# Reordered weight preparation, and the swapped keys' load moved to ScalarE's queue, in a fused attention and ternary feed-forward kernel

**Trace summary.** How to read it: one execution, slowest core, us unless ns; L and a number is a source line. 1 busy time by engine, 2 the same in 40 slices (tenths; PEclk the granted TensorE clock), 3 DMA queues, 4 the chain that set the end, 5 groups by cost and what they waited for, 6 DMA issues and landing times.

```text
span 1883.9 us, 41858 instructions
## 1 busy us (share of the span) xinstructions
PE 1820.1 (97%) x13875; PEld 681.7 (36%) x13875; DVE 1670.1 (89%) x4759; ACT 1591.1 (84%) x1924; POOL 536.8 (28%) x647
## 2 busy tenths in 40 slices
PE   6999999999789999999999999999999999999998
PEld 3556555555322323233232323323232322323223
DVE  5899999999789999999999999999999999999961
ACT  4676676675169999999999999999999999999994
POOL 1121121121244141523414152441415144141220
PEclk8999999999769999999999999999999999999999
DMA  5232333335422314041431414143141414324112
GB/s 185 68 106 84 90 104 89 89 100 123 103 63 46 58 24 65 22 73 25 78 54 49 65 45 84 32 83 53 50 65 45 79 35 84 53 50 65 36 36 81
DMA packets 160324, 129.01 MB, mean 68 GB/s; under 512 B 95344, under 2 KB 144752, under 8 KB 159768
## 3 DMA queue, kind: packets, MB, share of 16 engines
q1 hardware_dynamic: 159064, 126.84, 31.2%
q10 hardware_dynamic: 1088, 0.03, 0.0%
HBM read 74.60 MB, written 42.98 MB: 62 GB/s over the span
## 4 chain that ended last, share of the span: by engine, by line
PE 43%; ACT 15%; issue 8%; DVE 5%; DMA 1%; POOL 1%; SPq 1%; DVEq 0%; ACTq 0%; POOLq 0%
PE pv L1749 16%; ACT prob L1529 13%; PE sm L1711 10%; PE st L1734 10%; PE sm L1682 3%; PE st L1721 2%; DVE sm L1610 2%; ACT excess L1522 1%; DVE sm L1598 1%; PE sm L1675 1%; DVE pm L1615 1%; DMA scratch_i<-inverse 1%; DVE pm L1598 1%; DVE pm L1610 1%; ACT Y L1512 0%
## 5 line engine op out<-in xcount | busy, mean ns | idle before, releaser
L1529 ACT ACTIVATE prob<-st 128x1024 f32<-128x1024 f32 x1088 | 1048.1, 1028 | 53.6 <-PE st L1734 43.6
L1749 PE MATMUL pv<-prob,V 128*32 128x512 f32 (+3 forms) x5120 | 586.4, 539 | 0.3 <-ACT Y L1512 0.2
L1598 DVE CUSTOM_DVE_ANT_0 sm<-sm,mask 128x256 f32<-128x256 f32 (+3 forms) x1024 | 473.4, 520 | 32.0 <-PE sm L1711 27.3
L1711 PE MATMUL sm<-K,Q 48*128 48x512 f16 (+3 forms) x2112 | 479.7, 348 | 13.2 <-DVE pm L1598 5.5
L1734 PE MATMUL st<-Q,K 50*128 50x512 f16 (+3 forms) x2560 | 478.5, 352 | 9.8 <-ACT prob L1529 6.0
L1615 DVE TENSOR_REDUCE pm<-sm 128x1 f32<-128x512 f32 x640 | 412.0, 683 | 39.9 <-PE sm L1711 36.6
L1488 POOL TENSOR_SCALAR_AFFINE_SELECT prob<-prob 128x256 f32<-128x256 f32 (+1 forms) x448 | 191.4, 442 | 869.6 <-ACT prob L1529 860.5
L1610 DVE CUSTOM_DVE_ANT_0 sm<-sm,excess 128x512 f32<-128x512 f32 x448 | 301.2, 711 | 17.9 <-PE sm L1711 17.3
L1711 PEld LDWEIGHTS sm<-K,Q 48*128 48x128 f16 x2112 | 151.9, 95 | 327.9 <-DVE pm L1610 115.0
L1734 PEld LDWEIGHTS st<-Q,K 50*128 50x128 f16 x2560 | 125.7, 93 | 363.1 <-ACT prob L1529 265.2
L1522 ACT ACTIVATE excess<-st 128x1024 f32<-128x1024 f32 x218 | 220.4, 1024 | 8.7 <-DVE pm L1615 5.1
(11 more groups left out here) (201 smaller groups left out, 1899.4 us busy)
## 6 DMA issues: line engine op xcount, KB each, us to landing
Q<-scratch_q SPq DMA_DIRECT2D x102, 128.0 KB, 4.3
K<-scratch_k SPq DMA_DIRECT2D x102, 128.0 KB, 7.1
x<-in_x SPq DMA_DIRECT2D x16, 512.0 KB, 4.4
scratch_v<-Rt SPq DMA_DIRECT2D x64, 128.0 KB, 2.0
scratch_r<-Rt SPq DMA_DIRECT2D x16, 512.0 KB, 3.2
V_raw<-scratch_v SPq DMA_DIRECT2D x16, 512.0 KB, 10.1
Yc<-Y SPq DMA_DIRECT2D x124, 64.0 KB
spread<-scratch_i SPq DMA_DIRECT2D x124, 64.0 KB, 2.2
```

The costliest lines, as they stand in the source:

```text
L1529: act.activation(prob_of(quad, k)[:, :, :], st[number % ST][:, :, :], ACT.Exp).then_inc(exp_done, 1)
L1598: i = dve.tensor_tensor_reduce(x, x, mask[:, CH - block_width(t, k):], 1.0, -3e38, ALU.add, ALU.max, best(h, t, k))
L1711: i = pe.matmul(dst[:, at:at + width], lhsT=Q[slot][r, h // 2, t * P:(t + 1) * P], rhs=K[slot][r, h // 2, k * CH:k * CH + width], start=Tr ...
L1749: i = pe.matmul(pv[2 * DH * h:2 * DH * (h + 1), CH - width:CH], lhsT=V[quad % VSLOTS][:, j, h, :], rhs=prob_of(quad, u)[:, h % 2, at:at + ...
```

**Timings so far.**

| | before |
|---|---|
| median of 3 runs | 1885.85 us (1885.11 to 1886.77) |
| the profiled execution's own time | 1885.63 us |
| its span in the profile | 1883.9 us |
| mean granted TensorE clock | 0.982 |
| TensorE matmul busy | 1820.1 us (97%) |
| VectorE busy | 1670.1 us (89%) |
| ScalarE busy | 1591.1 us (84%) |
| GpSimd busy | 536.8 us (28%) |

**Task.**

```python
# attention: causal, 16 heads, DH = 16; latent width 64 per head
q_lat = (x @ Wq_down).reshape(b, t, H, L)          # k_lat, v_lat alike
q = jnp.concatenate([q_lat @ Wq_up_c, rope(q_lat @ Wq_up_e)], axis=-1)
k = jnp.concatenate([k_lat @ Wk_up_c, rope(k_lat @ Wk_up_e)], axis=-1)
v = v_lat @ Wv_up
att = softmax(where(causal, q @ k.T / sqrt(DH), -inf))
attention = (att @ v) @ Wc

# feed-forward: absmean(W) = sign(W) * min(round(|W| / (mean|W| + 1e-6)), 1)
h = gelu(xn @ absmean(W_fc).T)
h = layernorm(h, ln_w, ln_b)
ffn = h @ absmean(W_proj).T

out = x + attention(xn) + ffn
```

**Change tried.** In `make_weights` it reorders steps on VectorE, TensorE and ScalarE: the first ternary weight is made before the small up weights are spread; the fold of the first weight comes ahead of two small matmuls; the row of the scale's maxima is made later; the sums of absolute values go to another PSUM tile; the low halves of the normalised input are made earlier in VectorE's list; the column sums and their broadcast move ahead in TensorE's list, and the splits are interleaved with other steps. At the begin of `attention`, the constant rows (`ones`) are made and placed first, and the first load of `KC` is issued from ScalarE's queue instead of SyncE's.

```diff
@@ vector, make_weights
-                me.done(dve.tensor_scalar(thr[:, n:n + 1], sm[:, n:n + 1], 0.5 / (HID * C), 0.5 * W_EPS, ALU.mult, ALU.add))
+                me.done(dve.tensor_scalar(thr[:, n:n + 1], xp[:, n:n + 1], 0.5 / (HID * C), 0.5 * W_EPS, ALU.mult, ALU.add))
...
-            spread_up(0)
             threshold(0)
             ternary(0, fc, fneg, fter)
+            spread_up(0)
...
             max_diagonal(2, sm[0:2, P:2 * P], lrow, ldiag, s_ldiag)
+            low_x(0)
             dve.wait_ge(s_lall, 1)
...
+            low_x(1)
             row_max(0)
-            low_x(0)
             row_max(1)
             turned_max(0, 0, 2)
-            low_x(1)
+            dve.wait_ge(s_cs, 1)
+            dve.tensor_copy(csum[:, :, :], xp[0:2, :].rearrange("p (k c) -> p k c", k=2)).then_inc(s_csr, 1)
             reciprocals(0, 0, 2)
             dve.tensor_tensor(out=qkrec[:, :], in0=prec[:, 0:1], in1=prec[:, 1:2], op=ALU.mult).then_inc(s_qkrec, 1)
-            split((0, 1))
+            for m in range(2):
+                me.done(dve.tensor_scalar(highs[m], raws[m], prec[:, m:m + 1], None, ALU.mult))
             row_max(2)
-            turned_max(1, 2, 1)
-            dve.wait_ge(s_cs, 1)
-            dve.tensor_copy(csum[:, :, :], tp[1][0:2, :].rearrange("p (k c) -> p k c", k=2)).then_inc(s_csr, 1)
+            me.wait()
+            for m in range(2):
+                dve.scalar_tensor_tensor(out=lows[m], in0=raws[m], scalar=prec[:, m:m + 1], in1=highs[m], op0=ALU.mult, op1=ALU.subtract)
+                if m == 0:
+                    turned_max(1, 2, 1)
             reciprocals(1, 2, 1)
-            split((2,))
+            me.done(dve.tensor_scalar(highs[2], raws[2], prec[:, 2:3], None, ALU.mult))
             dve.wait_ge(s_cb, 1)
-            dve.tensor_scalar(w["NB"][:, :], tp[0][:, 0:C], -1.0, None, ALU.mult)
-            dve.tensor_scalar(w["CB"][:, :], tp[0][:, C:2 * C], lall[:, 1:2], None, ALU.mult)
+            dve.tensor_scalar(w["NB"][:, :], fo[:, 0:C], -1.0, None, ALU.mult)
+            me.wait()
+            dve.scalar_tensor_tensor(out=lows[2], in0=raws[2], scalar=prec[:, 2:3], in1=highs[2], op0=ALU.mult, op1=ALU.subtract)
+            dve.tensor_scalar(w["CB"][:, :], fo[:, C:2 * C], lall[:, 1:2], None, ALU.mult)
@@ scalar, make_weights
             turned_evac(1)
+            folded_evac(1)
             high_x(0)
-            folded_evac(1)
@@ tensor, make_weights
             total(0)
             turn_down(0)
-            pe.wait_ge(s_lmax, 1)
-            pe.matmul(sm[0:2, P:2 * P], lhsT=lmax[:, :], rhs=w["ident"][:, :], start=True, stop=True).then_inc(s_lrow, 1)
+            fold(0)
             pe.wait_ge(s_asump, 1)
             total(1)
-            fold(0)
             transpose_fc()
             turn_back(0)
             turn_down(1)
+            pe.wait_ge(s_lmax, 1)
+            pe.matmul(sm[0:2, P:2 * P], lhsT=lmax[:, :], rhs=w["ident"][:, :], start=True, stop=True).then_inc(s_lrow, 1)
             fold(1)
...
             fold(2)
+            pe.wait_ge(s_split, 1)
+            pe.wait_ge(s_thr, 4)
+            pe.wait_ge(s_xl, 2)
+            for k in range(2):
+                for hc in range(HC):
+                    i = pe.matmul(xp[0:2, k * C:(k + 1) * C], lhsT=lns[:, k, hc, :], rhs=w["WP"][:, hc, :], start=hc == 0, stop=hc == HC - 1)
+            i.then_inc(s_cs, 1)
+            turn_back(2)
             pe.wait_ge(s_pdiag, 1)
             pe.matmul(sm[:, 4:6], lhsT=ones[0:2, :], rhs=pdiag[0][:, :], start=True, stop=True).then_inc(s_pall, 1)
-            turn_back(2)
-            pe.wait_ge(s_split, 1)
-            pe.wait_ge(s_thr, 4)
-            for k in range(2):
-                for hc in range(HC):
-                    i = pe.matmul(tp[1][0:2, k * C:(k + 1) * C], lhsT=lns[:, k, hc, :], rhs=w["WP"][:, hc, :], start=hc == 0, stop=hc == HC - 1)
-            i.then_inc(s_cs, 1)
+            pe.wait_ge(s_csr, 1)
+            pe.matmul(fo[:, :], lhsT=ones[0:2, :], rhs=csum[:, :, :].rearrange("p k c -> p (k c)"), start=True, stop=True)\
+                .then_inc(s_cb, 1)
             pe.wait_ge(s_pmax, 3)
...
-            pe.wait_ge(s_csr, 1)
-            pe.matmul(tp[0][:, :], lhsT=ones[0:2, :], rhs=csum[:, :, :].rearrange("p k c -> p (k c)"), start=True, stop=True)\
-                .then_inc(s_cb, 1)
@@ before attention
+def load_kc(eng, scr, quad, kc, loaded):
+
+    b, hq = quad // QB, quad % QB
+    for r, a in enumerate(KROWS):
+        src = scr["K"].rearrange("a b (q p g e) t -> a b q g e p t", p=G // 2, g=2, e=DH)[1 - a]
+        for g in range(2):
+            eng.dma_start(kc[ROW * g + r * DH:ROW * g + (r + 1) * DH, :, :], src[b, hq, g, :, :, 0:2 * CH]).then_inc(loaded, 16)
@@ sync, attention
             def place_ones(s):
+                sp.wait_ge(ones_made, 1)
+                for g in range(2):
+                    sp.dma_start(K[s][ROW * g + KD:ROW * g + KD + 2, :, :], ones[:, 0:G * T // P]).then_inc(ones_placed[s], 16)
                 sp.wait_ge(kc_made, 1)
                 for g in range(2):
-                    sp.dma_start(K[s][ROW * g + KD:ROW * g + KD + 2, :, :], ones[:, 0:G * T // P]).then_inc(ones_placed[s], 16)
                     sp.dma_start(K[s][ROW * g + KD + 2:ROW * (g + 1), :, 0:2 * CH], KC[ROW * g + KD + 2:ROW * (g + 1), :, :])\
                         .then_inc(ones_placed[s], 16)
...
             sp.wait_ge(w["v_stored"], 16 + 16 * QB * NCH)
-            sp.wait_ge(ones_made, 1)
-            load_kc(0)
             place_ones(0)
             load_v(0)
             load_qk(sp, scr, 1, Q[1], K[1], qk_loaded[1])
             for s in range(1, SLOTS):
                 place_ones(s)
-            load_kc(1)
+            sp.wait_ge(apart_steps, 2)
+            load_kc(sp, scr, 1, KC, kc_loaded)
@@ gpsimd, attention
+            pool.memset(ones[:, :], SHIFT).then_inc(ones_made, 1)
             pool.memset(KC[:, :, :], 0.0).then_inc(kc_made, 1)
-            pool.memset(ones[:, :], SHIFT).then_inc(ones_made, 1)
@@ scalar, attention
+            act.wait_ge(kc_made, 1)
+            load_kc(act, scr, 0, KC, kc_loaded)
             for r in range(XAHEAD):
```

**After the run.** The kernel needs nearly the same time, 0.19% less.

| | before | after |
|---|---|---|
| median | 1885.9 us (1885.11 to 1887.57, 15 runs) | 1882.16 us (1880.8 to 1883.94, 15 runs) |
| ratio after to before | | 0.9981, 95% interval 0.9973 to 0.9989 |
| the profiled execution's own time | 1885.63 us | 1882.02 us |
| its span | 1883.9 us | 1880.3 us |
| mean granted TensorE clock | 0.982 | 0.984 |

The kernel became 3.7 us faster. TensorE's busy time fell by 1.2 us and the span by 3.6 us, so most of the gain is idle time. This is the timeline of the weights' stage after the change (start us, us, engine, line, operation, idle before and its releaser); the lines answer to the earlier trace rows.

A forecast was written before the change was run, and what follows sets the result against it. The prediction took two chains of short steps ahead of the compute-bound part as the bound, GpSimd's difference of keys setting attention's; -4.0 + 0.3 = -3.7 us gave 1882.1 us, range 1879.5 to 1885.0.

The forecast's parts named there:

- a gain of 4.0 us at the begin of attention: Begin of attention: GpSimd's differences of keys start near 504 instead of 507.83 us, 4 us gained.
- a loss of 0.3 us in the weights' stage: Weights' stage: it ends at about 41.9 us against 41.58, a loss of 0.3 us.
- ScalarE's queue, free at that time: Begin of attention: KC, wanted one operation (2.1 us) later, should arrive in time from ScalarE's queue.
- this competition: Begin of attention: transfers of two queues slow each other, so the copies land as late as before.
- The term for the issue itself: Begin of attention: loads off SyncE's queue save 2.7 us; hiding most of the constant's wait saves about 1.2 us.
- Upstream: Weights' stage: first ternary step no longer waits 1.81 us; about 1.5 us reaches the turning of the third weight.
- the early column sums: Weights' stage: 1.91 us of TensorE now ahead of the maxima's broadcast, on which VectorE's last steps (about 6.5 us) hang.
- The forecast's worst case: Whole kernel: copies land as late as before and column sums cost their full 1.91 us, giving 1887.7 us.
- a saved microsecond passes to the end: Both stretches: a microsecond saved on a chain of short steps before the long compute-bound part should reach the end.

**Why the prediction of the time held, with one half wrong.**

The time came out as forecast (1882.1 us forecast, 1882.16 measured), but not by the forecast sum. That had a gain of 4.0 us at the begin of attention and a loss of 0.3 us in the weights' stage.

**The main cause.** At the begin of attention GpSimd computes DK, the difference of keys on which TensorE's first scores wait. From the attention stage's first memset to the end of DK it took 22.23 us instead of 26.15. The new order lets the constant rows and the copies from KC into K go ahead of KC's load, and TensorE's wait for DK fell from 5.89 to 1.98 us. The weights' stage gave 1.45 us more: it ended at 40.13 us instead of 41.58. Each half tried alone saved about 1.6 us by the medians (intervals from 3.2 us faster to 0.4 us slower), together they saved 3.7.

**Attention, forecast 4.0 us: right on the trace, uncertain by the median.** The traced stretch shortened by 3.92 us, and by 3.8 with the new begin of attention alone (22.35 against 26.15). But with an untouched begin of attention behind a changed weights' stage, the copies from KC landed 2 us sooner (2.60 and 2.62 us against 4.63 and 4.42 in two traces of the kernel before), and the stretch took 24.13 and 24.15 us. Behind that weights' stage the change is worth only 1.9 us (22.23 against 24.13), or 2.6 us by another trace that has both (21.51 us). The median of that half alone, 1.6 us less, lies nearer to 1.9 than to 4.0. So how much of the 3.92 us is due to the order, and how much to a landing time whose cause is open, is not settled.

**ScalarE's queue, free at that time, would deliver KC before GpSimd wants it: wrong.** GpSimd waited 1.03 us for it. The last piece needed 5.65 us from issue to landing (5.75 and 4.95 us in two other traces), while the copies and the loads of V and Q from SyncE's queue were under way. With KC's load on SyncE's queue right behind the copies, and the loads of V and Q behind it, it needed 2.18 us, DK was done in 20.77 us instead of 22.23 (21.51 in the other trace), and the kernel took 1879.59 us. The forecast had named this competition only as the way to a loss. The Trainium skill's page "DMA: Bandwidth & Descriptors", section "Queues, rings and completion order", says that the queues of SyncE and ScalarE are rings on the same 16 DMA engines, which take turns between them packet by packet; the two landing times agree with that. The forecast's 4 us came out through two faults that cancel: the copies landed earlier than assumed (the differences began 8.07 us after the first memset instead of 13.05, a gain of 4.98), and the wait for KC took about 1.06 us of it back. The term for the issue itself, 2.7 + 1.2 us, was near: the last copy's issue began 8.35 us after the first memset in the kernel before, and 4.21 us after it with KC's load behind the copies on SyncE's queue, where the issues up to the copies are those of the changed kernel.

**The weights' stage, forecast as a loss of 0.3 us: wrong, it gained 1.45.** Other traces agree on the gain: the old order ended at 41.58, 41.81 and 41.92 us, the new one at 40.13, 40.17 and 40.21. Two terms were mis-sized. Upstream, up to the turning of the third weight, the forecast had 1.5 us and put them down to the ternary weight that no longer waits 1.81 us for small weights. The second half of that turning came 2.38 us earlier (28.81 against 31.19), and the matmul right behind it, which turns the row maxima (`w_pmax`), 2.04 us earlier (30.23 against 32.27), and for another reason. With two moves alone, ScalarE's copy of the second folded weight ahead of the input's high half and VectorE's first low half ahead of the row maxima, the turning of the maxima came at 30.01 us. The ternary weight was off the path: the normalised input started at 22.32 us with it and at 22.34 without, since VectorE waited 1.40 us later for the next small weights anyway.

Downstream the forecast let the early column sums cost about 1.8 us. The broadcast of the first maxima did come later, 3.51 us after the turning of the maxima instead of 1.31. But from there VectorE needed 6.39 us to the end instead of 8.00. Its row maximum of the third weight and the low halves now stand between steps that wait for TensorE, which may be why; no run tried that alone. The net cost was 0.59 us. The direction of this step was right: with the whole change but the sums put back behind the broadcast, the steps from the turning of the maxima on took 8.84 us instead of 9.90. Likewise the two moves alone ended the stage at 39.01 us, 1.1 us ahead of the whole change.

The forecast's worst case, 1887.7 us, did not come, and its sum is incomplete: it adds the full 1.91 us of the column sums and leaves out the 1.5 us that the forecast itself had gained upstream, with which it would be about 1886.3 us.

**What made up the difference.** A gain of 1.45 us instead of a loss of 0.3 would have given some 1880.4 us. The traced execution gave 1.62 us back in its last ten microseconds, where the granted clock fell to half and the last eight projection matmuls took 3.62 us instead of 1.99; another 0.52 us went in the long steady part, which is within what that part varies from trace to trace. That a saved microsecond passes to the end held up to the last copy of the weighted sums, 5.2 us earlier than before (1869.99 against 1875.21; 1876.95 in the second trace of the kernel before), and not behind it.

**What stays open.** The half clock met the last matmuls in four of eight traces (3.62 to 3.68 us), all four with the new order of the weights (in one of them without the early column sums), and spared them in the four others (1.99 us in each): twice the kernel before, once attention alone, once the two moves alone. The four with the half clock are also those whose eight matmuls started earliest, at 1872.47 to 1875.02 us against 1875.29 to 1880.34. Whether the order moves the fall of the clock, or the moment at which the tail begins, or eight traces fell so by chance, was not settled. The Trainium skill's page "TensorE: Matmul & The Clock Gate", section "Part 1: The HAM clock gate (the "warmup" mystery)", says that the number of matmuls at the slow clock varies between runs of one kernel; the two traces of the kernel before agree with each other at the tail, so no run here shows it there, but they differ in the weights' stage, where the granted clock from 16 to 18 us was 0.50 in one and 1.00 in the other. Nor was the copies' long landing in the kernel before settled. A median that agrees to 0.1 us with a forecast whose sum missed in one half is partly luck.

**What to carry to other kernels.**

Ask of a reordering which wait on the path it removes, and follow that one step; here two moved lines brought the upstream gain, one of the others (the column sums ahead of a broadcast) cost 1.06 us, and the most visible idle time removed (1.81 us) was worth nothing. A second DMA queue isn't a gift: here the load that was needed first came sooner from the same queue, ahead of the large loads (ready 9.75 us after the first memset), than from a queue of its own beside them (10.50 to 11.32 us). And compare stretches between landmarks in more than one trace: the two spans alone would have hidden a gain of 5.2 us with 1.6 us given back, and a single trace of the kernel before doesn't show that 2 us of a stretch can come and go with one copy's landing.

**What was not expected of the hardware.**

- The same copy of 56 KB from SBUF to SBUF, issued with the same spacing, landed in 4.63 and 4.42 us in one kernel and in 2.60 and 2.62 us in two others that differ from it only 450 us earlier.
- Of six loads of KC of 64 KB, issued right behind the copies on their queue, the last landed 2.18 us after its issue; from a second queue, beside the copies and the loads of V and Q, it took 5.65, 5.75 and 4.95 us in three traces.
- The tail of single matmuls behind the last long run of work can meet either level of the clock: eight matmuls took 1.99 or 3.62 us. The granted clock was 0.50 in the stretch from 1874 to 1876 us in one trace, and 1.00 up to 1882 us in the other.
